# Attention after the feed-forward layers, with 32-row score matmuls and one load order

### Which function is being tuned?

```python
xn = layernorm(x)                               # x: (32, 256, 128), eps 1e-5
q = xn @ wq.T + bq; qh = q.reshape(16, b, s, 8) # a plain reshape, not a split of heads
attn = softmax(qh @ qh.T / sqrt(128))           # keys = values = queries, 256 positions
a = (attn @ qh).reshape(b, s, 128) @ wu.T + bu
h = silu((xn @ w1.T) * w1_s) * ((xn @ w2.T) * w2_s)   # 128 -> 512, weights in {-1, 0, 1}
h = gelu((h @ h1.T) * h1_s)                           # 512 -> 512
h = gelu((h @ h2.T) * h2_s)                           # 512 -> 512
out = x + a + (h @ w3.T) * w3_s                       # 512 -> 128
```

### Which lines change?

The gated layer, both hidden layers and the last product come first, and attention comes last; the first scores and the last product overlap. The scores contract over the 32 rows of their own quadrant, so that no zeros are needed; keys and queries of a sub are transposed on DVE and moved by one DMA of 512 KB into a ring of four slots. The exponents have three slots of two banks. GELU writes back to its bank, and ACT and DVE take the high and the low part from there. The weights are kept as they were loaded; POOL rounds most of them (ACT the first half of the gated layer's), and DVE judges them by their low 16 bits. The query product comes after the third and fourth hidden units. The output chain runs for each sub, all on DVE, and there are five stores. The rows of x are laid out so that each partition reads 2 KB in one piece. The small parameters are loaded in two parts, and the load of the second weights waits for the first tile of x.

```diff
+UP_SLOTS = 3
+SCORE_SLOTS = 3
 WARM_UPS = 14
-Q_RING, K_RING = 3, 4
+RING = 4
+STORES = (0, 2), (2, 4), (4, 6), (6, 7), (7, 8)
...
+    def hidden_bank(n):
+        return bank[:, (4 + n) % 6]
+    def score_slot(i):
+        first = 2 * ((i + 1) % SCORE_SLOTS)
+        return bank[:, first:first + 2]
+    def sub_bank(s):
+        return bank[:, 6 + s % 2]
...
+            x = io["x"].rearrange("p (u s e) -> u p s e", u=TILES, s=SUB)
...
+            def move_turned(s):
+                sp.wait_ge(sem["turned"], 2 * (s + 1))
+                if s < 2:
+                    sp.wait_ge(sem["up_done"], UNITS)
+                elif s < RING:
+                    sp.wait_ge(sem["hidden_done"], 2 * UNITS)
+                else:
+                    sp.wait_ge(sem["scores_done"], 2 * HALVES * (s - RING + 1))
+                    sp.wait_ge(sem["v_done"], s - RING + 1)
+                sp.dma_start(moved_slots[s % RING].bitcast(F32), turned[:, s % 2]).then_inc(sem[f"moved{s % RING}"], 16)
...
+            sp.dma_start(mem["small"][:, 0:SMALL_A], io["small"][:, 0:SMALL_A]).then_inc(sem["small_a_loaded"], 16)
+            load_raw(0)
+            sp.wait_ge(sem["x_loaded0"], 16)
+            load_raw(1)
+            sp.dma_start(mem["small"][:, SMALL_A:SMALL], io["small"][:, SMALL_A:SMALL]).then_inc(sem["small_b_loaded"], 16)
             sp.dma_start(y_sum[:], io["xT"]).then_inc(sem["xT_loaded"], 16)
+            load_raw(2)
+            load_raw(3)
             for s in range(SUBS):
-                spread_queries(s)
-                if s == SUBS - 2:
-                    load_weights(2)
-            load_weights(3)
-            for n, (first, end) in enumerate(OUT_COLS):
-                sp.wait_ge(sem["ff_added"], n + 1)
-                sp.dma_start(io["out"][:, first:end], y_sum[:, first:end]).then_inc(sem["y_stored"], 16)
+                move_turned(s)
+            for first, end in STORES:
+                store(first, end)
...
+            def round_gate_weights():
+                pool.wait_ge(sem["raw_loaded0"], 16)
+                nc.gpsimd.tensor_copy(w_hi[:, W2:H1], raw[:, W2:H1]).then_inc(sem["gate_rounded"], 1)
+            def round_weights(n):
+                first, end = SECTIONS[n]
+                pool.wait_ge(sem[f"raw_loaded{n}"], 16)
+                for at in range(first, end, HID):
+                    nc.gpsimd.tensor_copy(w_hi[:, at:at + HID], raw[:, at:at + HID]).then_inc(sem["w_rounded"], 1)
...
+            power(0)
+            round_gate_weights()
+            power(1)
+            round_weights(1)
+            gated_low(0)
+            gated_low(1)
+            round_weights(2)
+            q_low(0)
             square_norms(0)
+            q_low(1)
             square_norms(1)
-            weight_remainders(0)
-            pool.wait_ge(sem["gated"], TILES * KB)
-            for s in range(SUBS):
-                if s < KB:
-                    split_hidden(KB + s)
-                normalise(s)
-                if s == SUBS - 4:
-                    weight_remainders(1)
-            weight_remainders(2)
-            weight_remainders(3)
+            round_weights(3)
...
+            def hidden_low(n):
+                layer, k = divmod(n, UNITS)
+                high, low = (h[:, k // KB, k % KB] for h in hidden_out[layer])
+                if n == 2 * UNITS - 1:
+                    dve.wait_ge(sem["gelu_done"], n + 1)
+                    nc.vector.tensor_copy(high, hidden_bank(n)).then_inc(sem["last_high_done"], 1)
+                    dve.wait_ge(sem["last_high_done"], 1)
+                else:
+                    dve.wait_ge(sem["high_done"], n + 1)
+                nc.vector.tensor_tensor(low, hidden_bank(n), high.bitcast(F32), ALU.subtract).then_inc(sem["low_done"], 1)
+            def judge_weights(n):
+                first, end = SECTIONS[n]
+                dve.wait_ge(sem[f"raw_loaded{n}"], 16)
+                low_halves = raw[:, first:end].bitcast(I16).rearrange("p (w two) -> p w two", two=2)[:, :, 0]
+                nc.vector.tensor_reduce(out=mem["low_bits"][:, n:n + 1], in_=low_halves, axis=AX.X, op=ALU.max, apply_absolute_value=True
+                                        ).then_inc(sem["weights_judged"], 1)
...
+            def turn(s):
+                src = q_parts[:, s // SUB, s % SUB].bitcast(F32)
+                dve.wait_ge(sem["q_low_done"], s // SUB + 1)
+                if s < 2:
+                    dve.wait_ge(sem["transposed"], TILES)
+                else:
+                    dve.wait_ge(sem[f"moved{(s - 2) % RING}"], 16 * ((s - 2) // RING + 1))
+                nc.vector.transpose(turned[:, s % 2, 0].rearrange("p (h j t) -> p j h t", h=HALVES, j=NJ),
+                                    src.rearrange("p j c d -> p j (c d)").unsqueeze(2).broadcast_to([P, NJ, 2, 2 * HD])).then_inc(sem["turned"], 1)
+                nc.vector.transpose(turned[:, s % 2, 1].rearrange("p (h j t) -> p j h t", h=HALVES, j=NJ),
+                                    src.unsqueeze(3).broadcast_to([P, NJ, 2, 2, HD])).then_inc(sem["turned"], 1)
...
+            for k in range(UNITS):
+                gate(k)
+                if k == 0:
+                    xn_low(1)
+                if k == 5:
+                    gated_low(2)
+                    gated_low(3)
+            for k in range(KB, UNITS):
+                gated_low(k)
+            for n in range(2 * UNITS):
+                if n == 2:
+                    add_bias_q(0)
+                if n == 3:
+                    add_bias_q(1)
+                if n == 4:
+                    judge_weights(0)
+                if n == 5:
+                    turn(0)
+                if n == 6:
+                    judge_weights(1)
+                if n == 7:
+                    turn(1)
+                if n == 8:
+                    judge_weights(3)
+                if n == 9:
+                    largest_norms()
+                if n == 10:
+                    judge_weights(2)
+                    worst_low_bits()
+                if n == 11:
+                    peak_score()
+                if n == 13:
+                    shift()
+                    values_out(0)
+                if n == 14:
+                    raise_flag()
                     values_out(1)
-                    q_low(1)
-                if s < KB:
-                    split_low(s, 1)
-                if s >= 1:
-                    turn_outputs(s - 1)
-                if 1 <= s < SUBS - 1:
-                    values_out(s + 1)
-                if s == 1:
-                    round_weights(1)
-                if s == 2:
-                    judge_remainders(0)
-                if s == SUB + 1:
-                    features_out(0)
-                if s == SUBS - 1:
-                    judge_remainders(1)
+                hidden_low(n)
+            turn(2)
+            add_feed_forward(0)
+            turn(3)
+            add_feed_forward(1)
+            for s in range(SUBS - 2):
+                turn_outputs(s)
+                if s == SUBS - 3:
+                    features_out(s)
+                values_out(s + 2)
+                if s < SUBS - 3:
+                    features_out(s)
+                if s + RING < SUBS:
+                    turn(s + RING)
+                add_attention(s)
...
+            def gelu(n):
+                layer, k = divmod(n, UNITS)
+                b = k % KB
+                act.wait_ge(sem["hidden_done"], n + 1)
+                nc.scalar.activation(hidden_bank(n), hidden_bank(n), ACT.Gelu, scale=scales[:, (2 + layer) * KB + b:(2 + layer) * KB + b + 1]
+                                     ).then_inc(sem["gelu_done"], 1)
+            def hidden_high(n):
+                layer, k = divmod(n, UNITS)
+                act.wait_ge(sem["gelu_done"], n + 1)
+                if layer == 1:
+                    act.wait_ge(sem["hidden_done"], UNITS)
+                nc.scalar.activation(hidden_out[layer][0][:, k // KB, k % KB], hidden_bank(n), ACT.Identity).then_inc(sem["high_done"], 1)
...
+            round_silu_weights()
+            xn_high(0)
+            for k in range(UNITS):
+                silu(k)
+                if k == 0:
+                    xn_high(1)
+                if 2 <= k < 2 + KB:
+                    gated_high(k - 2)
+            act.wait_ge(sem["tables_loaded"], 1)
+            load_table(ACT.Gelu)
+            for k in range(KB, UNITS):
+                gated_high(k)
             xn_whole(0)
-            xn_high(0)
-            xn_whole(1)
-            xn_high(1)
-            q_high(0)
-            for k in range(TILES * KB):
-                silu(k)
-                if k == TILES * KB - 3:
+            for n in range(2 * UNITS):
+                gelu(n)
+                if n < 2 * UNITS - 1:
+                    hidden_high(n)
+                if n == 0:
+                    xn_whole(1)
+                if n == 3:
+                    q_high(0)
+                if n == 4:
                     q_high(1)
```

(199 more changed lines are left out.)

510 lines of the change are left out of this document (167 added, 343 removed).

### What does the profiler show before the change?

One profiled execution on the slowest core, in us unless ns is written; L12 is line 12 of the kernel. 1 busy time (PEld: TensorE's weight loads), 2 busy tenths in 40 slices (PEclk: granted clock), 3 DMA queues, 4 the chain that ended last, 5 costly groups with the idle time before them and its releaser, 6 DMA issues.

```text
span 111.7 us, 1812 instructions; the slowest of 8 cores (107.1 to 111.7 us)
## 1 busy us (share of the span) xinstructions
PE 100.0 (89%) x667; PEld 71.8 (64%) x667; DVE 80.9 (72%) x147; ACT 62.6 (56%) x74; POOL 39.4 (35%) x40
## 2 busy tenths in 40 slices
PE   4957699968799999999999999999999999999830
PEld 4724497736776656666666654578688888887720
DVE  2499349999999899894132308259999999995930
ACT  5000845896699898988888889522224242424000
POOL 8279069960510384371109801010970130000000
PEclk9996559999999999999999999999999999999995
DMA  2989700021214231223940000200000000000050
GB/s 67 169 232 310 236 28 0 23 70 45 58 47 104 57 74 29 70 50 82 321 119 1 0 6 0 70 24 0 0 0 6 0 0 0 0 0 0 6 185 21
DMA packets 3901, 7.01 MB, mean 63 GB/s; under 512 B 688, under 2 KB 1968, under 8 KB 3632
## 3 DMA queue, kind: packets, MB, share of 16 engines
q1 hardware_dynamic: 3888, 6.84, 22.6%
HBM read 4.22 MB, written 0.52 MB: 42 GB/s over the span
## 4 chain that ended last, share of the span: by engine, by line
PE 72%; DVE 11%; DMA 8%; ACT 2%; SPq 1%; issue 1%
PE ring L674 27%; PE ring L603 18%; PE pair L634 16%; DMA staged<-in_weights 8%; DVE hf L284 4%; PE pair L573 3%; DVE mid_lo L278 2%; PE misc L646 2%; PE ring L588 2%; PE misc L653 2%; DVE x_nat L269 1%; DVE queries_turned L261 1%; ACT w_hi L476 1%; PE pair L559 1%; PE misc L688 1%
## 5 line engine op out<-in xcount | busy, mean ns | idle before, releaser
L506 ACT ACTIVATE probs<-ring,shift 128x1024 f32<-128x1024 f32 x32 | 35.4, 1117 | 5.1 <-PE ring L603 2.1
L518 ACT ACTIVATE hf<-ring,small 128x512 f32<-128x512 f32 x16 | 11.0, 690 | 21.5 <-PE ring L674 21.5
L634 PE MATMUL pair<-probs,v_aug 128*32 128x256 f32 x256 | 20.2, 391 | 0.0
L603 PE MATMUL ring<-mid_hi,mid_lo 128*128 128x256 f32 x96 | 17.5, 305 | 0.1
L603 PEld LDWEIGHTS ring<-mid_hi,mid_lo 128*128 128x128 f32 x96 | 13.1, 191 | 6.8 <-issue 5.8
L174 POOL TENSOR_TENSOR staged<-staged,w_hi 128x2048 f32<-128x2048 f32 (+2 forms) x4 | 13.1, 3281 | 10.2 <-DVE w_hi L316 10.2
L329 DVE STREAM_TRANSPOSE o_tok<-pair 128x512 f32<-128x512 f32 x8 | 5.7, 715 | 14.9 <-PE pair L634 14.9
L182 POOL TENSOR_TENSOR o_nat<-o_tok,o_inv 128x128 f32<-128x128 f32 x8 | 4.3, 539 | 28.3 <-DVE o_inv L331 28.3
L674 PE MATMUL ring<-up_hi,w_hi 128*128 128x512 f32 x32 | 13.6, 425 | 0.0
L674 PE MATMUL ring<-mid_lo,w_hi 128*128 128x512 f32 x32 | 12.6, 395 | 0.0
L674 PE MATMUL ring<-mid_hi,w_hi 128*128 128x512 f32 x32 | 12.6, 394 | 0.0
(11 more groups left out here) (97 smaller groups left out, 170.1 us busy)
## 6 DMA issues: line engine op xcount, KB each, us to landing
staged<-in_weights SPq DMA_DIRECT2D x2, 1024.0 KB, 9.5
mid_hi<-queries_turned SPq DMA_DIRECT2D x24, 64.0 KB, 2.0
x_nat<-in_x SPq DMA_DIRECT2D x2, 256.0 KB, 3.5
staged<-in_weights SPq DMA_DIRECT2D x1, 512.0 KB, 9.3
y_sum<-in_xT SPq DMA_DIRECT2D x1, 512.0 KB, 12.7
mid_lo<-queries_turned SPq DMA_DIRECT2D x8, 64.0 KB, 2.0
small<-in_small SPq DMA_DIRECT2D x1, 281.0 KB, 7.1
staged<-in_weights SPq DMA_DIRECT2D x1, 256.0 KB, 2.8
```

The source lines that it names most:

```text
L506: nc.scalar.activation(probs[:, n % E_RING, half].rearrange("p g m -> p (g m)"), ring[:, 2 * half:2 * half + 2].rearrange("p g n -> p (g n)"),
L518: nc.scalar.activation(hf[:, n % 8], ring[:, n % 4], ACT.Gelu, scale=scales[:, (2 + layer) * KB + b:(2 + layer) * KB + b + 1]).then_inc(se ...
L603: last = nc.tensor.matmul(ring[:, g, c * POS:(c + 1) * POS], kt[:, s % K_RING, h, c * P:(c + 1) * P], q_spread[s % Q_RING][:, g, h * POS:( ...
L634: last = nc.tensor.matmul(out, v_aug[:, s % 2, h, c, g], probs[:, n % E_RING, g // 2, g % 2, c * POS:(c + 1) * POS], start=(c == 0), stop= ...
```

### How long did it take before?

| What | us |
|---|---|
| median of 3 timed runs | 113.58 (113.19 to 114.15) |
| span of the profiled execution, slowest core | 111.7 |
| PE busy | 100.0 (89%) |
| DVE busy | 80.9 (72%) |
| ACT busy | 62.6 (56%) |
| POOL busy | 39.4 (35%) |

### Did it help?

Run time went down by 12.8%.

The changed kernel takes 98.95 us (median of 6 runs, 98.79 to 100.37), the kernel before 113.51 us beside it: a ratio of 0.872, 95% interval 0.868 to 0.875, or 14.6 us less. The profiled span went from 111.7 to 97.2 us.

The account below looks back on a forecast made before the run. Attention was taken as bound by ACT. Hidden layers start near 18.5 us and end near 51.5, first exponent 53.5, attention ends at 90, about 8 more give span 98; timed runs lie about 1.9 above: 100 us, range 96 to 106.

Parts of the forecast that it names:

- ScalarE becomes the limit of attention: Attention: with cheaper scores on PE and the last product hidden beside the first exponents, ACT (ScalarE) becomes the limit, ending at 90 us.
- 32 exponents of 1117 ns are 35.7 us, 36.5 with gaps: Attention on ACT: 32 exponents at 1117 ns each take 35.7 us, or 36.5 us with gaps.
- 32-row scores should take less PE time: Attention on PE: score matmuls over 32 rows should take less time than 128-row ones; no separate size given.
- milder rival: Attention: four quadrants' scores run one after another at the old price, PE-bound at about 2.6 us per group, 105 us; no chance given.
- The start: Before the hidden layers: gated layer starts near 10 us, some 8 us of ACT work follow, hidden layers start near 18.5 us.
- The hidden layers, the gap and the tail: Hidden: about 30 us PE work, 2.5 query product, 0.5 flips and values; GELU and Exp table about 2; tail about 8.
- The strongest rival: Attention: PE, no longer full, drops to half clock, taking some 60 us; kernel ends near 123 us; slower by over 1%: 0.04.

### Why was the prediction right, and where its steps missed?

The forecast was 100 us (96 to 106), the time is 98.95, and the kernel takes 12.8% less time than before. The main cause of the 14.6 us is made of two parts of like size, which add up. First, TensorE's work for attention shrank: score matmuls over the 32 rows of one quadrant, issued for all four quadrants in one turn, cost less than half of those over 128 rows, and a sub of attention (two of its 16 groups) takes 4.18 us instead of 5.09. With the score matmuls of the changed kernel put back to 128 rows (which changes the values, but no other instruction) it took 104.81 us, so this part is worth 5.9 us. Second, the gated layer starts at 10.4 us instead of 16.7. With the query products and all small parameters put back ahead of it the kernel took 104.54 us, so this part is worth 5.6 us, with the dip of the clock that the query products meet there. With both put back it took 109.79 us. The remaining 3 to 5 us (14.6 less the two parts, or 109.79 us against 114.57 for the kernel before in the same job) were not taken apart by a run. The traces put them in the gated layer, which no longer carries the keys and queries (10.5 instead of 12.1 us), in the tail (8.2 instead of 9.0), and in attention, which became 8.4 us shorter where the row count explains 5.9; the GELU and table load that nothing hides (2.2 us) and 0.5 us in the hidden layers go off again.

**"ScalarE becomes the limit of attention": nearly.** The 32 exponents cover 32.8 us with 0.3 us of idle time, and over the whole stage ScalarE is the fuller engine (32.65 of 33.20 us against 31.45 on TensorE). But once attention has filled, a sub takes 4.18 us, where ScalarE alone would need 4.0: exponents that nothing holds start every 1.00 us, and once in each sub one starts 1.18 us behind the one before it. The chain that ended last runs on TensorE there, with 4.08 us of matmuls and a pause of 0.10 in each sub. The two engines are level, and TensorE still sets the pace by a little. The pause ends soon after VectorE's addition of an earlier sub to the output (71.33 + 0.35 us, the next weighted values at 71.83), for which these weighted values wait in the program; that this addition is what holds them was not tested.

**"32 exponents of 1117 ns are 35.7 us, 36.5 with gaps": mis-sized by 3.4 us.** From the start of the first exponent to the end of the last are 33.1 us. The duration of one (1.119 us in the mean) is not the pace: each starts before the one ahead of it has ended, 93 to 169 ns before where nothing holds it, and the step from start to start is then 1.00 us. The Trainium skill ("ScalarE: Activation LUTs", "What ACT_TABLE_LOAD costs") states an overlap of about 93 ns for back-to-back ACTIVATEs; the trace agrees in the first ones of a row (93 and 96 ns), and farther on it shows more. The kernel before, where most exponents waited for TensorE, shows the same pace in the few that did not wait:

```profile
32.89 2.12 ACT L506 ACTIVATE probs<-ring,shift 128x1024 f32<-128x1024 f32 x2
```

Two exponents of 1.11 us take 2.12 us there, so the second started 1.00 us behind the first.

**"32-row scores should take less PE time": right only together with the new order.** One sub of attention, at full clock, in us:

| | four scores, eight weighted values in turn | eight and sixteen |
|---|---|---|
| 128-row scores | 5.09 (kernel before) | 5.04 |
| 32-row scores | 5.11 in the old kernel, 5.31 in the changed one | 4.18 (kernel after) |

Neither alone gains anything, and the traces show a different reason in each kernel. In the kernel before, the four scores of a turn did become cheaper (2.49 to 1.72 us per sub), but the value product over 128 rows that follows them in each turn went from 0.02 to 0.21 us. In the changed kernel the value products stand together, and there the short turn uses two quadrants only. The quadrants run beside each other, one matmul of each starting within 0.01 us, so that four scores of two quadrants took 0.43 us and eight scores of all four 0.44. To this comes the change from one matmul shape to the other: the last of the four rounds of weighted values costs 0.33 us where the two before it cost 0.22 each, so that sixteen take 1.00 us and twice eight 1.14. The Trainium skill ("TensorEngine Tiling (Array Packing)", "Key Properties") says that changing the tiling mode drains TensorE; the trace agrees in these two prices, 0.33 against 0.22 and 0.21 against 0.02 us. The prediction's milder rival (the quadrants' scores run one after another at the old price, 105 us) did not come about, as the quadrants ran side by side; its price was right, for the run with 128 rows measured 104.81.

**The start: right for the gate, too early by 2.4 us for the hidden layers.** The gated layer was put near 10 us and started at 10.4. The hidden layers were put at 18.5 us, after some 8 us of ScalarE work beside which the splitting of the gated values was to run, and they started at 20.9. ScalarE had done its part for the sixth of eight gates at 18.3 us (5.89 us of work in 7.94, the rest waits). What the prediction put at nothing stood behind that on VectorE: the gate's own multiplication, 0.75 us, and two splits, 1.75 us, which did not run beside but ahead of the first hidden product. This error of +2.4 us and that of -3.4 us in the exponents cancelled to a good part: the total was nearer than its terms, and that is luck.

**The hidden layers, the gap and the tail: right in their sums.** 32.7 us were measured where 33 were put. In the chain of waits these are 29.0 us of hidden products (30 put), 1.8 of query products (2.5 put), and 1.9 of flips, value products and the first scores (0.5 put). To the first exponent 2.2 us were measured where 2 were put, and behind the last one 8.4 us (97.2 - 88.8) where 8 were put.

**The strongest rival (TensorE loses its clock in attention, 123 us) did not come about here, but it was real.** The kernel before, with nothing changed but 32-row scores, took 141.10 us: the clock fell to 1.2 GHz behind a gap ahead of attention and stayed there for 63 us, close to the 60 us that the rival had worked out. One core in one run of that kernel kept its clock and was done after 106.4 us, so the same attention can be run at either level. With that gap filled by 12 matmuls the same attention ran at 2.4 GHz and the kernel took 114.73 us. The changed kernel enters attention straight from the dense hidden layers and the last product, and its clock held throughout; it also held there when scores and weighted values took turns of four and eight as in the kernel before (106.60 us). So in these runs what stood ahead of attention decided whether 32-row scores kept the clock, and the new order puts the densest stage there. This rests on these few runs.

What stays open: how much further TensorE could fall back in this attention before the clock goes, what part of the 5.6 us of the start is the dip of the clock, and what each smaller part of the change (rounding on GpSimd, the weights judged by their low bits, five stores) is worth by itself.

### What carries over to other kernels?

In this kernel matmuls over 32-row quadrants paid when all four quadrants were issued in one turn and no matmul over 128 rows stood inside the turn: count the turns between matmul shapes, and the quadrants in each, not only the matmuls. Enter a stretch of small matmuls from dense work without a gap, and look at the granted clock first when such a change makes a kernel slower. When a stage changes from waiting to back-to-back, take its pace from the start-to-start step of neighbours that wait for nothing (1.00 us here, to be seen in the kernel before too), not from the mean duration of one instruction (1.12 us).

### What did the hardware show that was not expected?

- With 32-row scores put into the kernel before, TensorE was shown busy for 63.00 of 63.00 us and yet the granted clock stayed at 0.50. The Trainium skill ("TensorE: Matmul & The Clock Gate", "What's actually happening") says that a monitor sets the clock by how busy TensorE has been recently. The trace does not agree if busy is read as the profile's busy time: by that the clock ought to have risen, and the measurement decides. The same kind of work kept a clock that was already high (1.00 through 36 us of attention in the run with the filled gap).
- At the low clock eight weighted values went from 0.57 to 1.01 us, four scores from 0.43 to 0.72 and the value product from 0.21 to 0.33; one such turn took 2.06 us instead of 1.21.
- One small matmul over 128 rows (32 columns) cost 0.02 us between 128-row scores and weighted values, and 0.21 us between 32-row scores and weighted values.
- Moving the query product, two tiles of it, in front of the gated layer cost 5.6 us in all, twice the estimate; a tile's product there took 2.07 us at a lowered clock against 0.89 us between hidden units.
